# Moving the arithmetic of a normalization's deviations and scales from VectorE to GpSimd in a decoder layer

**Trace summary.** The page is one execution under the profiler, slowest core; times in us unless marked ns, Lnnn a source line. Parts: engine busy times, 40 slices in busy tenths (PEclk is TensorE's granted clock), DMA queues, the critical chain, the costliest instruction groups (busy, mean ns, idle before and its releaser), DMA issues.

```text
span 1014.0 us, 17571 instructions
## 1 busy us (share of the span) xinstructions
PE 995.7 (98%) x5408; PEld 836.8 (83%) x5408; DVE 691.0 (68%) x2185; ACT 596.4 (59%) x1923; POOL 243.6 (24%) x233
## 2 busy tenths in 40 slices
PE   8999998999999999999999999999999999999998
PEld 7877776787888878888888888888888888888886
DVE  8347786798888757666666765755756765856456
ACT  3127776533343387767666676767676676767531
POOL 2606625633647311010101111110101011110100
PEclk9999999999999999999999999999999999999999
DMA  8201101453544443222212211321321221320102
GB/s 266 63 22 43 58 7 43 123 187 127 187 145 167 145 125 91 66 73 66 81 62 74 70 52 52 100 65 41 111 65 41 88 78 43 97 57 22 33 1 84
DMA packets 52596, 84.20 MB, mean 83 GB/s; under 512 B 7232, under 2 KB 14400, under 8 KB 52544
## 3 DMA queue, kind: packets, MB, share of 16 engines
q1 hardware_dynamic: 49680, 82.33, 25.4%
q10 hardware_dynamic: 2864, 1.22, 0.5%
HBM read 64.65 MB, written 18.87 MB: 82 GB/s over the span
## 4 chain that ended last, share of the span: by engine, by line
PE 79%; POOL 1%; DMA 1%; ACT 1%; issue 1%; DVE 1%; ACTq 0%; POOLq 0%; SPq 0%
PE bank L1358 21%; PE bank L1359 21%; PE bank L1360 21%; PE bank L1602 5%; PE bank L1620 5%; PE bank L1682 1%; PE bank L1696 1%; PE bank L1786 0%; PE bank L1763 0%; PE bank L1709 0%; ACT pt L802 0%; PE bank L1366 0%; DMA keys<-kt_b 0%; DMA ring<-in_ctx_t 0%; DMA kt_b<-keys 0%
## 5 line engine op out<-in xcount | busy, mean ns | idle before, releaser
L802 ACT COPY pt<-blocks 32x128 f32<-32x128 f32 x720 | 213.6, 297 | 15.2 <-DVE blocks L1210 6.3
L452 POOL TENSOR_TENSOR bm<-maskb,pb 128x512 f32<-128x512 bf16 x64 | 75.4, 1178 | 549.1 <-DVE nmx L1174 549.1
L769 ACT ACTIVATE sc<-sc,nmx 128x128 f32<-128x128 f32 x256 | 99.8, 391 | 113.9 <-DVE nmx L1174 113.8
L1174 DVE CUSTOM_DVE_ANT_0 sc<-bank,bm 128x128 f32<-128x128 f32 x256 | 58.9, 286 | 78.4 <-issue 78.2
L1358 PE MATMUL bank<-r_x,r_a 128*128 128x512 f32 x256 | 105.1, 411 | 0.0
L1358 PE MATMUL bank<-r_q,r_o 128*128 128x512 f32 x256 | 100.8, 394 | 0.5 <-DVE r_o L1203 0.5
L1358 PE MATMUL bank<-r_q,r_c 128*128 128x512 f32 x256 | 99.9, 390 | 0.9 <-POOL r_q L480 0.9
L1359 PE MATMUL bank<-r_x,r_a 128*128 128x512 f32 x256 | 100.0, 390 | 0.0
L1360 PE MATMUL bank<-r_x,r_a 128*128 128x512 f32 x256 | 99.9, 390 | 0.0
L1359 PE MATMUL bank<-r_q,r_o 128*128 128x512 f32 x256 | 99.7, 389 | 0.0
L1360 PE MATMUL bank<-r_q,r_o 128*128 128x512 f32 x256 | 99.6, 389 | 0.0
(11 more groups left out here) (229 smaller groups left out, 2330.2 us busy)
## 6 DMA issues: line engine op xcount, KB each, us to landing
ring<-in_xv SPq DMA_DIRECT2D x32, 256.0 KB, 2.6
ring<-in_xk SPq DMA_DIRECT2D x32, 256.0 KB, 2.9
kt<-keys SPq DMA_DIRECT2D x32, 256.0 KB, 2.6
ring<-in_xq SPq DMA_DIRECT2D x32, 256.0 KB, 3.7
ring<-in_xo SPq DMA_DIRECT2D x32, 256.0 KB, 3.8
kt_b<-keys SPq DMA_DIRECT2D x32, 256.0 KB, 2.7
ring<-in_ctx_t SPq DMA_DIRECT2D x16, 256.0 KB, 2.8
keys<-sc SPq DMA_DIRECT2D x16, 256.0 KB, 2.2
```

Of the source, the lines that this page charges most:

```text
L452: nc.gpsimd.tensor_tensor(bm[:, q % 2, :, :], maskb[:, HB * n:HB * n + HB, :], pb[:, h, :].unsqueeze(1).broadcast_to((P, HB, P)), ALU.add)\
L769: nc.scalar.activation(t, t, ACT.Exp, scale=-1.0, bias=nmx[:, 0, b:b + 1], accum_out=sums[:, 0, b:b + 1]).then_inc(xs_exp, 1)
L802: ins = nc.scalar.copy(pt_b[j * SQ:(j + 1) * SQ, :, i * SQ:(i + 1) * SQ], turned_in[i * SQ:(i + 1) * SQ, j, :, :])
L1174: nc.vector.tensor_tensor_reduce(scb[:, b, :], SX[:, b * P:(b + 1) * P], bm[:, q % 2, b, :], -1.0, BIG, ALU.add, ALU.min, nmx[:, 0, b:b + ...
```

**Timings so far.**

- median of 3 runs: 1014.98 us (1014.79 to 1016.74)
- the profiled execution's own time: 1015.79 us
- its span in the trace: 1014.0 us
- TensorE busy: 995.7 us, 98% of the span
- VectorE busy: 691.0 us, 68%
- ScalarE busy: 596.4 us, 59%
- GpSimd busy: 243.6 us, 24%
- granted clock of TensorE, whole span: 0.998
- granted clock, 230.5 to 240.0 us: 1.00
- granted clock, 249.5 to 259.0 us: 0.82

**Task.**

```python
def _layernorm(x, axis=-1, eps=1e-05):
    m = jnp.mean(x, axis=axis, keepdims=True)
    v = jnp.var(x, axis=axis, keepdims=True)
    return (x - m) / jnp.sqrt(v + eps)

def _rmsnorm(x, weight):
    var = jnp.mean(jnp.square(x), axis=-1, keepdims=True)
    return x * jax.lax.rsqrt(var + EPS) * weight

# in _L0_xattn_ref(hidden_states, key_value_states, ...)
x = _rmsnorm(hidden_states, ln_weight)
h_q = (x @ w_q.T).reshape(b, lq, H, DH)
h_k = (key_value_states @ w_k.T).reshape(b, lk, H, DH)
...
return hidden_states + out

# in the reference
x = x + _L0_xattn_ref(_layernorm(x, axis=-1), ctx_4096, mask, ...)
```

**Patch.** The two chains on VectorE are taken out. VectorE only aggregates the statistics of the eight tiles behind pair 1 and raises a new semaphore. GpSimd works out the deviations behind its weight sums for pair 3, and the scales behind those for pair 4. Each of its dependent instructions waits for the one before by a semaphore of its own. The first guess of the root takes one instruction (a multiplication by -0.5 and an addition on the integer view) in place of two, and a step of the refinement four instructions in place of three.

```diff
@@ -242,7 +242,7 @@
         one_rdy, col_mm, col_sb, low_mm, low_sb, lg_rdy, lg_exp, g_rdy, gt_mm, gt_sb, f_mm, f_add, out_st = (
             sem("one_rdy"), sem("col_mm"), sem("col_sb"), sem("low_mm"), sem("low_sb"), sem("lg_rdy"), sem("lg_exp"),
             sem("g_rdy"), sem("gt_mm"), sem("gt_sb"), sem("f_mm"), sem("f_add"), sem("out_st"))
-        dve_seq = sem("dve_seq")
+        dve_seq, pool_seq, mo_rdy = sem("dve_seq"), sem("pool_seq"), sem("mo_rdy")
 
 
         cw_v = conv_w.rearrange("t (k p) c -> p t k c", p=P)
@@ -528,6 +528,42 @@
             weight_sums(0)
             weight_sums(1)
 
+            linked = [0]
+
+            def link(ins):
+                linked[0] += 1
+                ins.then_inc(pool_seq, 1)
+                pool.wait_ge(pool_seq, linked[0])
+
+            def rsqrt():
+
+                link(nc.gpsimd.tensor_scalar(rs[:].bitcast(I32), ve[:].bitcast(I32), -0.5, float(0x5F3759DF),
+                                             ALU.mult, ALU.add))
+                for _ in range(3):
+                    link(nc.gpsimd.tensor_tensor(nt[:], rs[:], rs[:], ALU.mult))
+                    link(nc.gpsimd.tensor_tensor(nt[:], nt[:], ve[:], ALU.mult))
+                    link(nc.gpsimd.tensor_scalar(nt[:], nt[:], -0.5, 1.5, ALU.mult, ALU.add))
+                    link(nc.gpsimd.tensor_tensor(rs[:], rs[:], nt[:], ALU.mult))
+
+            def deviations():
+
+                pool.wait_ge(mo_rdy, 1)
+                link(nc.gpsimd.tensor_scalar(ve[:], mv[:, :, 1], 1.0, EPS, ALU.mult, ALU.add))
+                rsqrt()
+                nc.gpsimd.tensor_scalar(r1[:], rs[:], 1.0, 1.0, ALU.mult, ALU.add)
+                nc.gpsimd.tensor_tensor(mr[:], mv[:, :, 0], rs[:], ALU.mult)
+                nc.gpsimd.tensor_tensor(u1[:], rs[:], rs[:], ALU.mult)
+
+            def rms():
+
+                link(nc.gpsimd.tensor_tensor(ve[:], mv[:, :, 1], u1[:], ALU.mult))
+                link(nc.gpsimd.tensor_scalar(ve[:], ve[:], 1.0, EPS, ALU.mult, ALU.add))
+                link(nc.gpsimd.tensor_scalar(u1[:], rs[:], 1.0, 0.0, ALU.mult, ALU.add))
+                rsqrt()
+                link(nc.gpsimd.tensor_tensor(u1[:], u1[:], rs[:], ALU.mult))
+                link(nc.gpsimd.tensor_tensor(mu[:], mv[:, :, 0], u1[:], ALU.mult))
+                nc.gpsimd.tensor_scalar(mu[:], mu[:], -1.0, 0.0, ALU.mult, ALU.add).then_inc(u_rdy, 1)
+
             def residual(b):
 
                 pool.wait_ge(h_rdy, b + 1)
@@ -543,6 +579,10 @@
             bias_mask((0, 0), 0)
             for p in range(2, KP):
                 weight_sums(p)
+                if p == 3:
+                    deviations()
+                elif p == 4:
+                    rms()
                 for b in ROWS_OUT.get(p, ()):
                     row_out(b)
                 for b in ROWS_IN.get(p, ()):
@@ -984,20 +1024,12 @@
                 dve.wait_ge(pj_mm, b + 1)
                 nc.vector.tensor_tensor(acc[:, b, :], acc[:, b, :], PJ[b][:, :], ALU.add).then_inc(pj_add, 1)
 
-            def rms():
-
-                cols = slice(0, B)
-                v, r = mv[:, cols, 1], rs[:, cols]
-                nc.vector.tensor_scalar(r1[:, cols], r, 1.0, None, ALU.add)
-                nc.vector.tensor_tensor(mr[:, cols], mv[:, cols, 0], r, ALU.mult)
-                link(nc.vector.tensor_tensor(u1[:, cols], r, r, ALU.mult))
-                link(nc.vector.tensor_tensor(ve[:, cols], u1[:, cols], v, ALU.mult))
-                link(nc.vector.tensor_scalar(ve[:, cols], ve[:, cols], EPS, None, ALU.add))
-                link(nc.vector.tensor_copy(u1[:, cols], r))
-                rsqrt(cols)
-                link(nc.vector.tensor_tensor(u1[:, cols], u1[:, cols], r, ALU.mult))
-                nc.vector.scalar_tensor_tensor(mu[:, cols], mv[:, cols, 0], -1.0, u1[:, cols], ALU.mult, ALU.mult)\
-                    .then_inc(u_rdy, 1)
+            def tile_moments():
+
+                dve.wait_ge(st_rdy, 2 * B)
+                for b in range(B):
+                    ins = nc.vector.bn_aggr(mv[:, b, :], st[:, b, :])
+                ins.then_inc(mo_rdy, 1)
 
             def xtile_rest(b):
                 t = slice(b * P, (b + 1) * P)
@@ -1149,9 +1181,7 @@
                     for b in range(HB, B):
                         stats(b)
                 if p == 1:
-                    moments(0, 1, B)
-                if p == 4:
-                    rms()
+                    tile_moments()
                 if p in TURNED:
                     xtile_rest(TURNED[p])
                     xtile_rest(TURNED[p] + 1)
```

**After the run.** The kernel needs nearly the same time, 0.26% less.

| | before | after |
|---|---|---|
| median of 8 runs each, same chip | 1015.77 us (1014.54 to 1018.42) | 1013.03 us (1012.08 to 1014.75) |
| ratio, 95% interval | | 0.9974 (0.9964 to 0.9983) |
| span of the profiled execution | 1014.0 us | 1010.3 us |
| VectorE busy | 691.0 us | 684.4 us |
| GpSimd busy | 243.6 us | 251.1 us |

What follows compares the result with a forecast made beforehand. TensorE, busy for 98% of the span, was taken to bound the kernel; removing its stop (2.2 us with its first matmul) and the low clock behind it (1.6 us) gives 1014.98 - 3.8 = 1011.2 us, range 1010.4 to 1013.4 us.

Steps and rivals of the forecast that it cites:

- The main cause: Last product of pair 5: TensorE waits for ScalarE's copy, late after waiting 6.07 us for VectorE's scales; 3.8 us to gain.
- taking the deviations behind pair 1 off VectorE: Chain behind pair 1: it stops TensorE nowhere, so taking it away frees VectorE only.
- The price of small instructions on GpSimd: GpSimd's two chains, 17 and 19 small instructions: estimated 0.3 us each, so 5.1 us and 5.7 us.
- The prediction's way to a slower kernel: GpSimd: 0.8 us per linked instruction, pair 5's weight sums 9 us late, about 1021 us; chance of slower 0.08.
- That ScalarE then copies early enough: ScalarE, first product of pair 5: rows normalized by 242.0, copy done by 242.6, 4 us before TensorE needs the bank.
- The size of TensorE's stop: TensorE ahead of the last product of pair 5: a stop of 1.97 us, 2.2 us with its first matmul.
- The low clock behind the stop: TensorE behind that stop: clock 0.82, matmuls 0.63 us long for some 3.4 us; some 1.6 us of the gain.

**Why the prediction was right about the cause, and too large in one term.**

**The main cause.** The change is faster because ScalarE gets the scales of the second normalization before it needs them. In the kernel before, VectorE delivered them at 245.2 us, ScalarE had waited 6.07 us for them, copied the first product of pair 5 late, and TensorE, busy for 98% of the span, stood for 1.97 us ahead of the last product of that pair. After the change they are ready at 231.7 us and TensorE runs through at that place. Which engine works them out does not matter: with both chains left on VectorE and the scales one pair earlier the ratio was 0.9975 (0.9965 to 0.9986), the same as the change's 0.9974; with the scales on GpSimd, as in the change, but so late that TensorE stood for 2.59 us, it was 1.0013 (1.0004 to 1.0022).

**That taking the deviations behind pair 1 off VectorE is worth nothing by itself: right.** With only the deviations moved to GpSimd the ratio was 0.9995 (0.9986 to 1.0004), and TensorE's stop was still 1.97 us.

**The price of small instructions on GpSimd: right.** The prediction estimated 0.3 us each, from the lengths of sums at 256 and 512 columns (0.74 and 1.29 us) and the passing from one instruction to the next; measured were 0.28 us from start to start of dependent ones, 4.9 and 6.2 us for the two chains, where 5.1 and 5.7 us had been worked out. These two lengths give 2.15 ns per column, so that 8 columns are nearly all fixed cost. The Trainium skill, GPSIMD Engine Reference, section 3.1, states about 2.6 cycles per element for an addition of two tensors on GpSimd, whose clock it gives as 1.2 GHz; by my estimate from these figures that is 2.17 ns. The trace agrees. The prediction's way to a slower kernel, 0.8 us for each of these instructions and about 1021 us in all, did not come; nor is 1021 worked out there, since its 9 us of delay on top of 1011.2 us would be 1020.2 us.

**That ScalarE then copies early enough: right.** ScalarE's copy was done at 243.1 us (242.6 had been worked out), 4.2 us before TensorE wanted the bank. With the scales on GpSimd 8.4 us later still, at 240.1 us, the ratio to the kernel before was 0.9978 (0.9969 to 0.9987).

**The size of TensorE's stop: right.** From start to start it cost 2.13 us beyond a normal step; over executions at full clock it was worth 2.05 us (1012.5 us in 27 executions before, 1010.45 us in 18 without the stop).

**The low clock behind the stop: the mis-sized term.** The prediction counted some 1.6 us for the matmuls at half speed that followed the stop in the one trace it read, as if every execution had them and the change removed them. Over 45 executions of the kernel before, only 18 had a mean granted clock below 1.000; by the medians of their spans they were 1.65 us longer than the others. Spread over all, that is 0.4 x 1.65 = 0.66 us. With the 2.05 us of the stop it makes 2.7 us, against the prediction's 3.8 us (2.2 us of stop with its first matmul, and 1.6 us of low clock). This divides up the difference of 2.8 us between the median spans of the same executions (1013.2 us for all 45, 1010.4 us for all 27 without the stop), so it is no independent check. That the change measured 2.7 us in device time as well is in part luck: its executions take 0.6 us more outside the span than those before, and the interval of the ratio allows 1.7 to 3.7 us. In one trace of a kernel with the stop of 1.97 us, the one with only the deviations on GpSimd, the clock behind the stop was 1.00 throughout.

Nor did the change remove the low clock. It came in 9 of 27 executions without the stop, and in the trace after the change it lies at 172 to 180 us, behind waits that both kernels have. In this trace it cost less there than the 1.6 us behind the stop: TensorE reached the first key product 1.6 us later than in the trace before, but no longer had to wait the 0.99 us for a copy of ScalarE that it had met there at full clock, so that two products later only 0.6 us were left. By the medians the executions without the stop were no longer with low clock than without (1010.4 and 1010.45 us), which 9 of them are too few to make sure. Where the low clock of these 18 executions of the kernel before fell is not known, since the one traced was another; that it was behind the stop fits their 1.65 us, but is argued and not shown. Against it stands the kernel with only the deviations on GpSimd, with the same stop: its 5 executions with low clock were only 0.45 us longer than its 6 without (1013.1 and 1012.65 us). By that kernel the low clock would add 0.2 us to the stop in an average execution (an estimate, 5/11 x 0.45), by the kernel before 0.66 us. So the 2.05 us of the stop are shown, and the rest of the gain in spans is not laid to a cause.

**What to carry to other kernels.**

Ask of small arithmetic on a side engine only when its consumer needs the result; here one changed number on the engine that had the work was worth as much as moving all of it. Price a stop of the bounding engine by the gap from start to start, and what the clock does behind it by how many executions show it, not by the one that was traced. A slow stretch just ahead of a wait can be partly paid for by that wait: in the trace after the change 1.6 us of delay became 0.6 us.

**What the runs showed of the hardware that was not expected.**

A stop of TensorE does not always lower its clock. Around the end of a stop of 1.97 us, from 248 to 254 us, the granted clock was 0.72 in the trace before, and 1.00 in the trace with only the deviations on GpSimd; it was at half speed (the lower of its two levels, 1.2 of 2.4 GHz, with matmuls 0.43 us apart instead of 0.227) at once behind one of 2.59 us. Behind two waits of 0.94 to 0.96 us near 172 us it fell to 0.79 over 172 to 180 us in three traces and stayed at 1.00 in four.

Some of VectorE's small instructions waited out those of GpSimd. In the kernel before, three of the scales' instructions on 128 x 8 values took 0.67 to 0.71 us, and the next ones 0.17 us. First VectorE, then GpSimd:

```profile
240.76 0.71 DVE L993 TENSOR_TENSOR u<-rs 128x8 f32<-128x8 f32 x1
241.50 0.67 DVE L994 TENSOR_TENSOR ve<-u,mv 128x8 f32<-128x8 f32 x1
242.20 0.17 DVE L995 TENSOR_SCALAR ve<-ve 128x8 f32<-128x8 f32 x1
```

```profile
240.70 0.74 POOL L518 TENSOR_TENSOR sraw<-ring 128x256 f32<-128x256 f32 x1
241.40 0.74 POOL L523 TENSOR_TENSOR sraw<-ring,sraw 128x256 f32<-128x256 f32 x1
```

Each of the two long ones ended 0.03 us behind the sum that GpSimd was at (241.44 and 242.14). The Trainium skill, SBUF — State Buffer, section "Who interferes with whom", says that VectorE and GpSimd share one pair of ports as an exclusive lock, and that a VectorE instruction with two inputs in SBUF contends for it with a GpSimd instruction that reads SBUF. These two rows, a square and a product, agree. With a third instruction, which ended 0.02 us behind GpSimd's sum after 0.70 us, these waits made the scales some 1.6 us later in the kernel before: an estimate from 2.08 us for three that would take 0.17 us each. The stop is 1.97 us. The three lengths came again, at 0.70, 0.70 and 0.66 us, with the scales one pair earlier on VectorE. No run tried the chain without these collisions.
